# Attention: average matmuls of a query tile done in one run, with six probability buffers

### What is the reference?

```python
q, k, val = (proj(Wq), proj(Wk), proj(Wv))           # proj: (x @ W), split into heads
R_hat = (1.0 + jnp.exp(vv)) / (1.0 + jnp.exp(vv - wv * R))
scores = jax.nn.relu(jnp.einsum('bhqd,bhkd->bhqk', q, k)) * R_hat[None]
scores = jnp.where(causal[None, None], -jnp.inf, scores)
attn = jax.nn.softmax(scores / np.sqrt(hd).astype(x.dtype), axis=-1)
ctx = jnp.einsum('bhqk,bhkd->bhqd', attn, val)
```

### What was edited?

The average matmuls of a query tile are all done when its last unit is due: 2 units in one run for tile 0, as before, and 4 units in one run for tile 1, where before there were two runs of 2. The buffers of probabilities become 6 in place of 4, since a unit's probabilities can now be held until three more units have theirs.

```diff
+    PB = 6
...
-        probs = [sb(f"probs{p}", [P, UNIT]) for p in range(4)]
+        probs = [sb(f"probs{p}", [P, UNIT]) for p in range(PB)]
...
+        sizes = [group.count(group[u]) for u in range(NU)]
...
-                                probs[u % 4][:, n * P:(n + 1) * P], start=(j == 0), stop=(j == blocks - 1),
+                                probs[u % PB][:, n * P:(n + 1) * P], start=(j == 0), stop=(j == blocks - 1),
...
             def average(g, u, pair):
 
-                if u % 2 == 1:
-                    average_of(g - 1, u - 1, pair)
-                    average_of(g, u, pair)
+                if ends[u]:
+                    for n in range(sizes[u] - 1, -1, -1):
+                        average_of(g - n, u - n, pair)
...
             def exp(g, u, pair):
-                if not first(g, 4):
-                    act.wait_ge(averaged, g - 3)
+                if not first(g, PB):
+                    act.wait_ge(averaged, g - (PB - 1))
...
-                    nc.scalar.activation(probs[u % 4][:, half * 512:(half + 1) * 512], turned_bank[half][:, :],
+                    nc.scalar.activation(probs[u % PB][:, half * 512:(half + 1) * 512], turned_bank[half][:, :],
```

### Where does the old version spend its time?

The page is one execution under the profiler, slowest core; times in us unless marked ns, Lnnn a source line. Parts: engine busy times, 40 slices in busy tenths (PEclk is TensorE's granted clock), DMA queues, the critical chain, the costliest instruction groups (busy, mean ns, idle before and its releaser), DMA issues. The chain is left out here.

```text
span 790.9 us, 17116 instructions
## 1 busy us (share of the span) xinstructions
PE 546.6 (69%) x5170; PEld 458.3 (58%) x5171; DVE 477.4 (60%) x1725; ACT 375.5 (47%) x677; POOL 490.2 (62%) x497
## 2 busy tenths in 40 slices
PE   0097998830007999367699999999998740049996
PEld 0054655630006999344588888888886730049996
DVE  0468888429923444278688888878784962014442
ACT  1466887434002222146578888887886310012331
POOL 3557787324782655546778788787875716726554
PEclk9995777665557999879699999999999965569998
DMA  9992000001212333238622332323220002223331
GB/s 238 283 296 71 0 2 1 0 0 40 103 70 78 97 96 90 58 98 243 200 94 76 107 94 98 103 82 120 75 67 1 1 1 80 107 77 99 94 95 32
DMA packets 58277, 70.51 MB, mean 89 GB/s; under 512 B 6485, under 2 KB 50778, under 8 KB 55936
## 3 DMA queue, kind: packets, MB, share of 16 engines
q1 hardware_dynamic: 48448, 55.33, 24.3%
q0 software_dynamic: 5568, 12.63, 4.6%
q10 hardware_dynamic: 4224, 2.10, 1.0%
HBM read 38.50 MB, written 30.09 MB: 87 GB/s over the span
## 5 line engine op out<-in xcount | busy, mean ns | idle before, releaser
L1202 POOL TENSOR_TENSOR t_weighted<-t_weighted,t_top 128x1024 f32<-128x1024 f32 x96 | 180.5, 1894 | 41.0 <-DVE t_top L1161 25.2
L1222 ACT ACTIVATE t_probs<-t_turned 128x512 f32<-128x512 f32 x192 | 104.3, 598 | 11.4 <-PE t_turned L1096 11.3
L1096 PE MATMUL t_turned<-ident,t_weighted 128*128 128x128 f32 x768 | 104.1, 280 | 2.4 <-ACT t_probs L1222 2.3
L721 PE MATMUL e_xT_bank<-ident,e_xt 128*128 128x128 f32 x78 | 22.8, 294 | 117.8 <-DMA e_xt<-slots 114.9
L647 ACT ACTIVATE e_hidT<-e_hid_bank 128x512 f32<-128x512 f32 x78 | 46.6, 597 | 114.9 <-PE e_hid_bank L729 114.9
L688 DVE COPY e_up_w<-w 128x512 f32 x78 | 33.4, 428 | 111.4 <-PEq L412 44.0
L544 POOL DMA_INDIRECT slots<-routed,slot x64 | 66.5, 1040 | 46.6 <-DVE slot L498 27.7
L1169 DVE CUSTOM_DVE_ANT_0 t_weighted<-t_score,table 128x256 f32<-128x256 f32 x256 | 92.8, 421 | 2.0 <-PE t_turned L1096 2.0
L1096 PEld LDWEIGHTS t_turned<-ident,t_weighted 128*128 128x128 f32 x768 | 87.3, 143 | 6.0 <-issue 3.9
L729 PE MATMUL e_hid_bank<-e_xT,e_up_w 128*128 128x128 f32 x624 | 87.3, 285 | 0.2
L739 PE MATMUL e_y_bank<-w,e_hidT 128*128 x624 | 82.8, 276 | 0.2
(11 more groups left out here) (197 smaller groups left out, 1131.2 us busy)
## 6 DMA issues: line engine op xcount, KB each, us to landing
slots<-blank SPq DMA_DIRECT2D x2, 5011.5 KB, 32.7
e_xt<-slots SPq DMA_DIRECT2D x78, 128.5 KB, 2.1
qs<-query_parts SPq DMA_DIRECT2D x48, 192.0 KB
ks<-key_parts SPq DMA_DIRECT2D x48, 192.0 KB
query_parts<-p_split_q SPq DMA_DIRECT2D x16, 192.0 KB, 2.8
key_parts<-p_split_k SPq DMA_DIRECT2D x16, 192.0 KB, 3.6
values<-v_ones SPq DMA_DIRECT2D x16, 144.0 KB, 2.1
x<-in_L_attn_a_x ACTq DMA_DIRECT2D x8, 256.0 KB, 8.4
```

The lines of the kernel that those rows point to most:

```text
L1096: last = nc.tensor.transpose(turned_bank[half][:, j * P:(j + 1) * P], weighted[u % W][:, (half * 4 + j) * P:(half * 4 + j + 1) * P], const ...
L1202: nc.gpsimd.tensor_tensor(view, view, tops[u % W][:, 0:heads].unsqueeze(2).broadcast_to((P, heads, (tile + 1) * P)), ALU.subtract).then_in ...
L1222: nc.scalar.activation(probs[u % 4][:, half * 512:(half + 1) * 512], turned_bank[half][:, :], ACT.Exp).then_inc(exped, 1)
```

### What were the times without the change?

| | before |
|---|---|
| median of 3 executions | 792.83 us (790.38 to 794.24) |
| profiled execution, its own time | 792.59 us |
| profiled execution, span | 790.9 us |
| TensorE (PE) busy | 546.6 us, 69% |
| VectorE (DVE) busy | 477.4 us, 60% |
| ScalarE (ACT) busy | 375.5 us, 47% |
| GpSimd (POOL) busy | 490.2 us, 62% |
| average matmuls, L1116 | 1536 records, 51.5 us busy |
| window 520 to 540 us: PE, DVE, ACT, POOL busy | 19.50, 17.59, 15.69, 15.94 us |

### Faster or slower?

New time over old: 1.0164, so slower.

| | before | changed |
|---|---|---|
| median of 6 executions each | 793.81 us | 806.47 us (804.82 to 807.81) |
| ratio to before | | 1.0164, 95% interval 1.0137 to 1.0192 |
| profiled execution, span | 790.9 us | 805.7 us |
| PE, DVE, ACT, POOL busy | 546.6, 477.4, 375.5, 490.2 us | 550.5, 477.6, 374.7, 490.2 us |
| one batch in the attention loop, mean of 11 | 13.73 us | 14.62 us |

The change made the kernel slower, by 1.0164 x 793.81 - 793.81 = 13.0 us (10.9 to 15.2). The last row is the distance between the starts of a batch's first scores in the timeline: (586.75 - 435.67) / 11 before, (584.76 - 423.93) / 11 after. The difference, 0.89 us a batch, is 13 to 14 us over the 15 to 16 batches; the loop explains the whole loss. The busy times of the page hardly move (TensorE's by 3.9 us, the others' by less than 1): the same work is done, but a part of it stands elsewhere.

A forecast was written before the change was run, and what follows sets the result against it. A chain through TensorE and VectorE, 13.71 us a batch, was taken to bound attention. Adding 0.99 us x 16 batches, less perhaps one batch at an end, gave 792.8 + 15.5 = 808.3 us, range 801 to 812.

The forecast's parts named there:

- The ring: Attention loop: TensorE from fifth to sixth unit's scores, then VectorE without a gap; 13.71 us a batch sets the pace.
- The step that is hidden: Third step: without averages of units 3 and 4, TensorE comes some 1.2 us earlier and only waits longer.
- The bubbles: Gaps beside average runs, 0.17 us before, 0.22 us behind; one pair a batch goes, 6.2 us, without gain.
- The size of the term: Fifth step, ahead of the sixth unit's scores: the added averages cost 0.99 us a batch, +16 us over 16 batches.
- The strongest way to the other side: TensorE's busy time is the limit, the extra run is absorbed, 6.2 us come off: 786.6 us; faster by over 0.5%: 0.04.

### Why was the prediction right?

**The main cause.** Slower by 13.0 us was measured. The average of units 3 and 4 of each batch was moved from a stretch of TensorE that is hidden behind VectorE to a stretch that VectorE waits for, between the scores of the fifth and of the sixth unit. With the addition alone (those 16 matmuls done in both places) the kernel took 804.35 us, 1.0168 times the kernel before, as the whole change does (1.0164); with the removal alone (those matmuls not done at all) it took 793.21 us, 0.9988 times. Six buffers alone made 1.002 times, with 1 within the interval (0.9981 to 1.0058).

**The ring.** The prediction said that the pace of 13.71 us a batch is set by a chain through both engines: VectorE weighs the third unit, TensorE then does the fifth unit's scores, transposes, averages and the sixth unit's scores, and VectorE works without a gap until the third unit of the next batch. Right. The changed kernel keeps every part of it but one: 9.04 us from VectorE's restart to the next fifth unit in both traces, while the way from the run of averages to the sixth unit's scores grew from 0.99 to 1.86 us.

**The step that is hidden.** It said that the work taken out of the third step only makes TensorE wait longer before the fifth unit, as it comes there some 1.2 us earlier. Right in kind: with the removal alone a batch took 13.73 us, as before. The size was less: the wait before the fifth unit grew by 0.76 us, from 0.50 to 1.26 us, in the changed kernel. Most of the rest went into a wait that the prediction did not have, of TensorE's transposes behind the fourth unit's scores for ScalarE's exp, 0.3 us a batch (4.8 us in 14 waits).

**The bubbles.** It said that one pair of the short gaps beside a run of averages goes in each batch, 6.2 us in all, but off the ring. Right in both: 16 of each kind went, 6.1 us in all, and the removal alone, where 16 and 15 went, gained nothing.

**The size of the term.** Here the sum missed a little: 0.99 us a batch were put down for the second run of two, and 0.87 to 0.89 us came (1.86 - 0.99 in the one batch shown; 14.62 - 13.73 over eleven). The 0.99 us was the distance from a run's start to the next scores, and so it held the switch from the averages to the scores, which is paid once when two runs become one: in the trace of the kernel before, the scores begin 0.21 us after the start of the last average matmul, where within the run the next group of matmuls would have come after 0.09 us. The records say the same, 1.94 - 1.06 = 0.88 us. With 0.88 in place of 0.99 the sum over the same 15 to 16 batches is 13 to 14 us and not 15.5; 13.0 were measured, with 10.9 to 15.2 as its interval.

**The strongest way to the other side** was that TensorE, busy 19.5 of 20 us, is the real limit, so that its earlier arrival takes up the longer run and 6.2 us come off. It fell: with a run and its bubbles taken from every batch the time stood still, where a limit by TensorE's sum would have given 771 us. TensorE had only 0.50 us of open wait ahead of the fifth unit's scores, but that small wait told that something else ends last there.

**What the prediction did not see.** It counted the run of two that already stood in the fifth step as a link of the ring, by which leaving it out would give back its 0.99 us a batch. With that run left out of the kernel before (789.49 us, 0.9967 times) only 0.25 us a batch came off: ScalarE's row of relu, exp and copy ends nearly as late. The Trainium skill, page "TensorE: Matmul & The Clock Gate", section "Architectural detail: the array is 16× 32×32, not 1× 128×128", says of ScalarE that its queue is strictly first in, first out; the trace of that kernel agrees, as the sixth unit's relu waited behind the copy until 538.22 although its scores were done at about 537.4. So of the work in that place about 0.75 us cost nothing, and what the change put there on top (0.88 us) was paid for in full (0.89 us a batch). In the changed kernel the run of averages delays that relu by both ways, for the copy ahead of it needs the averages too: the copy was done at 539.76 and the scores at about 539.80. Freeing one of the two alone was not tried. And with all averages one step later (799.77 us, 1.01 times) the run of four fell into what the trace shows as a second ring, in which VectorE waits 1.49 us for a buffer of weighted scores. A long run on an engine that works in order costs where another engine's next input stands behind it and that engine has run out of other work.

### What carries over to other kernels?

In a software pipeline, ask of each piece of work not how long it is but which wait it stands in front of. Look for the engine's own waits in one period: work taken away ahead of such an open wait gives nothing (13.73 us a batch with the removal alone, and as many before), and work added behind it, ahead of what another engine waits for, can be paid in full (0.89 us a batch for 0.88 us of matmuls). That another path ends nearly as late shows only when work is taken away there (0.25 us a batch for 0.99). Merging runs saves the gaps between them, and here it made the hold-up of VectorE longer (from 1.13 to 2.00 us), so it is safer to leave such work spread over steps with slack than to gather it in one; a finer split than that of the kernel before was not tried. Removing a piece alone and adding it alone, one run each, tells both halves of a move apart.

### What did the runs show of the hardware?

Four times fewer matmuls, with weights of 128 columns in place of 9, took as long: 8 records in 1.06 us against 32 in 1.06 us. In the traces the wide matmuls start 111 to 112 ns apart. The narrow ones start in groups of four, 6 to 7 ns apart within a group, and from one group's start to the next about 110 ns pass (114 ns behind the first). A group of four narrow matmuls so costs what one wide matmul costs, and the 32 more records of the changed kernel are eight groups, 8 x 110 ns = 0.88 us. In each group four heads go to four different partition ranges of the output bank (offsets of 32); whether that is what lets them go together was not tested.

The Trainium skill, page "TensorE: Matmul & The Clock Gate", section "LDWEIGHTS (loading the stationary operand)", puts a load at its columns divided by 1.2, in ns. That is 107 ns for 128 columns, to which the 111 ns between two wide loads here are close. It is 7.5 ns for 9 columns; loads within a group start 7 ns or less apart, but each is recorded with about 91 ns, and the group takes 110 ns.
